# Last expert of a mixture layer: its last two chunks taken half by half of the tokens, its scale and add in turn, and the scaling ahead of it moved forward

## The chip, the cores and the metric

One Trainium2 chip, all 8 cores, the batch of 32 split into 4 sequences a core, with no exchange between cores. The metric is the device time in microseconds of the slowest core. Engines: TensorE (PE; its weight loads are PEld), VectorE (DVE), ScalarE (ACT), GpSimd (POOL), and SyncE (SP), whose queue issues most DMAs.

## What is computed

The reference runs a causal-like convolution over 375 time steps (248 come out), a gated long convolution (attention-like block), and then a mixture of 8 experts. This change lies in the last one. Cut to what matters:

```
gates = softmax(xf @ Wg + bg); the two best experts of 8, renormalised -> combine [token, expert]
hidden = relu(einsum('td,edf->etf', xf, W1) + b1)        # D = 128, F = 512
eout   = einsum('etf,efd->etd', hidden, W2) + b2
out    = einsum('te,etd->td', combine, eout)             # h + out is the result
```

Every expert is computed for every token; combine is zero where an expert was not chosen.

## The kernel before

**Tiles.** A core has 4 sequences of 248 positions, taken in T = 2 turns of 496 tokens (TOK), the tokens along the free axis and the 128 features on the partitions. A turn has 8 experts with FC = 4 chunks of 128 hidden features each, so 64 steps in all (STEPS), numbered j = 0 to 63. Step j works on chunk f = j mod 4 of expert e = (j // 4) mod 8.

**A step.** Each product is made of three matmuls, as values are split into a high and a low part: w_hi by high, w_lo by high, w_hi by low. `up` (lines 772, 773, 776) writes a chunk of the hidden layer to one of two PSUM banks. ScalarE applies relu with bias into `hid` (line 1056) and copies it rounded to `hid_hi` (line 1062, semaphore hid_h). VectorE subtracts, `hid_lo = hid - hid_hi` (line 1454, semaphore hid_l). `down` (lines 794, 795, 816) multiplies by the second weights and sums the four chunks of an expert in PSUM; its last matmul of a chunk raises down_mm. `hid_hi` and `hid_lo` have four buffers, `hid` three.

**An expert's end.** VectorE scales: (sum + b2) times the combine weights, read from PSUM and SBUF, into `scaled` (line 1420, function `scale`). GpSimd adds `scaled` to the residual tile `h2` (line 452, semaphore added), the residual of 128 x 496. `scaled` has two buffers. The combine weights come to `cb` by DMA.

**The order around the change.** Every engine runs its own instructions in the written order, and semaphores tie them. TensorE does `up` of step j and then `down` of step j - 5 in the last steps, and after `up` of step 63 the five remaining `down`: step 59, the last of expert 6, and steps 60 to 63, expert 7. Expert 7 of the second turn is computed in two halves of 248 tokens, each in a PSUM bank of its own (`last_down`, `half_of`): for every chunk three matmuls of half 0, three of half 1 (lines 794, 795, 807). The last matmul of half 0 raises down_half, the last of half 1 raises down_mm.

VectorE does the subtraction of step 62, then `scale` of expert 6, then the subtraction of step 63. Then it scales half 0 and half 1 (line 1471) and adds half 0 and half 1 to the residual itself (line 1476), after a wait for GpSimd's addition of expert 6. SyncE stores each half when half_added is raised (line 333), and the kernel ends when both stores have landed.

Of the kernel before, what the change touches and what calls it, by code (L numbers as in the profile page):

```python
# [14 lines left out]
P = 128  # L15
# [6 lines left out]
T = B // NB  # L22
# [4 lines left out]
NE, FF = 8, 512  # L27
FC = FF // P
# [22 lines left out]
def build(nc, x, start, lagw, uv, uv_first, wo, rows, w1, w2, lag_dft, fwd_parts, inv_parts, out):  # L51
    comb_dram = nc.dram_tensor("comb_dram", [T, NE * GROUPS, HALF], F32).ap()

    with ExitStack() as ctx:
        def sem(name):
            return ctx.enter_context(nc.semaphore(name))
# [88 lines left out]
        EH = NE // 2  # L145
        w2_hi, w2_lo, w2_raw = [None, None], [None, None], [None, None]

        def second_weights(half):
# [31 lines left out]
        NR = 4  # L180
        NH = 3
        hid = [sb(f"hid{r}", [P, TOK]) for r in range(NH)]
        hid_hi = [sb(f"hid_hi{r}", [P, TOK], F32R) for r in range(NR)]
        hid_lo = [sb(f"hid_lo{r}", [P, TOK], F32R) for r in range(NR)]
# [59 lines left out]
        top_steps, route_steps, comb_done, combT, cT_done = (  # L244
            sem(n) for n in ("top_steps", "route_steps", "comb_done", "combT", "cT_done"))
# [4 lines left out]
        up_mm, hid_r, hid_h, hid_l, down_mm = sem("up_mm"), sem("hid_r"), sem("hid_h"), sem("hid_l"), sem("down_mm")  # L250
        scaled_done, added, out_stored = sem("scaled_done"), sem("added"), sem("out_stored")
        down_half, half_added = sem("down_half"), sem("half_added")
# [16 lines left out]
        STEPS = T * NE * FC  # L269

        def half_of(h):

            return slice(LO * h, LO * h + LO)

        def last_down(h):

            return (bank[2 + (NE - 1) % 2], AT)[h][:, half_of(h)]

        def col(c):
            return start_sb[:, c:c + 1]  # L280
# [180 lines left out]
        def _(pe):  # L461
# [6 lines left out]
            def keep_busy(n, at=7, of=busy):  # L468

                for _ in range(n):  # L470
# [7 lines left out]
                      start=True, stop=True).then_inc(z_done, 1)  # L478
# [278 lines left out]
            LAG, MORE = 4, STEPS - 12  # L757
# [20 lines left out]
            def down(t, k):  # L778
                e, f = k // FC, k % FC
                j = NE * FC * t + k  # L780
                if j == 0:
                    pe.wait_ge(odd_used, 2 * B)
                if f == 0:
                    if t == 0 and e < EH:
                        pe.wait_ge(w2_lo_in[e // 2], 16)
                    elif t == 0:
                        pe.wait_ge(w2_lo_done, e - EH + 1)
                    if t > 0 or e >= 2:
                        pe.wait_ge(scaled_done, NE * t + e - 1)
                w = slice(P * f, P * f + P)  # L790
                w_hi, w_lo = w2_hi[e // EH][:, e % EH, w], w2_lo[e // EH][:, e % EH, w]

                def high(o, a):
                    pe.matmul(o, w_hi, a, start=f == 0, stop=False)  # L794
                    pe.matmul(o, w_lo, a, start=False, stop=False)  # L795


                if t == T - 1 and e == NE - 1:

                    if f == 0:  # L800
                        pe.wait_ge(cT_done, T)
                    pe.wait_ge(hid_h, j + 1)
                    for h in range(2):
                        high(last_down(h), hid_hi[k % NR][:, half_of(h)])
                        if h == 0:
                            pe.wait_ge(hid_l, j + 1)
                        mm = pe.matmul(last_down(h), w_hi, hid_lo[k % NR][:, half_of(h)], start=False, stop=f == FC - 1)
                        if h == 1:
                            mm.then_inc(down_mm, 1)
                        elif f == FC - 1:  # L810
                            mm.then_inc(down_half, 1)
                    return
                pe.wait_ge(hid_h, j + 1)
                high(DOWN[e % 2][:, 0:TOK], hid_hi[k % NR][:])
                pe.wait_ge(hid_l, j + 1)
                pe.matmul(DOWN[e % 2][:, 0:TOK], w_hi, hid_lo[k % NR][:], start=False, stop=f == FC - 1  # L816
                          ).then_inc(down_mm, 1)

            for t in range(T):
                for k in range(NE * FC):  # L820
# [20 lines left out]
                    j = NE * FC * t + k  # L841
                    if LAG <= j < MORE:
                        down((j - LAG) // (NE * FC), (j - LAG) % (NE * FC))
                    elif j > MORE:
                        down(t, k - LAG - 1)
            for k in range(NE * FC - LAG - 1, NE * FC):
                down(T - 1, k)

        @block.scalar
        def _(act):  # L850
# [234 lines left out]
        def _(dve):  # L1085
# [242 lines left out]
            def prep_lo(t):  # L1328
                dve.wait_ge(hi2, t + 1)
                dve.tensor_tensor(hl3[t][:, 1], xn2[:], hl3[t][:, 0].bitcast(F32), ALU.subtract).then_inc(lo2, 1)  # L1330

            def prep_top(t):

                dve.wait_ge(gate_mm, t + 1)
                parts = AT[0:HALF, 0:2 * NE * GROUPS].rearrange("p (g k e) -> p g k e", k=2, e=NE)
                bias = start_sb[0:HALF, C_BG:C_BG + NE].unsqueeze(1).to_broadcast([HALF, GROUPS, NE])
                dve.tensor_tensor(lg[:], parts[:, :, 1], bias, ALU.add).then_inc(lg_high, 1)
                dve.wait_ge(lg_high, t + 1)
                dve.tensor_tensor(lg[:], parts[:, :, 0], lg[:], ALU.add).then_inc(lg_done, 1)
                dve.wait_ge(lg_done, t + 1)  # L1340
                for g in range(GROUPS):
                    dve.max(top[:, g], lg[:, g]).then_inc(top_steps, 1)

            def prep_index(t):
                dve.wait_ge(top_steps, 8 * t + GROUPS)
                for g in range(GROUPS):
                    dve.max_index(topi[:, g], top[:, g], lg[:, g]).then_inc(top_steps, 1)
                dve.tensor_tensor(gap[:], top[:, :, 1], top[:, :, 0], ALU.subtract).then_inc(gap_done, 1)
# [33 lines left out]
            for k in range(2):  # L1382

                f = slice(FREQ * k, FREQ * k + FREQ)
# [30 lines left out]
            def scale(t, e):  # L1415
                dve.wait_ge(down_mm, NE * FC * t + FC * e + FC)
                dve.wait_ge(cb_in[e // CE], 16 * t + 16)
                if t > 0 or e >= 2:
                    dve.wait_ge(added, NE * t + e - 1)
                dve.scalar_tensor_tensor(scaled[e % 2][:], bank[2 + e % 2][:, 0:TOK], col(C_B2 + e), cb[:, e],  # L1420
                                         ALU.add, ALU.mult).then_inc(scaled_done, 1)

            for t in range(T):
                for k in range(NE * FC):
                    if t == 0:
                        if k == 0:
                            prep_top(0)
                            prep_index(0)
                        if k == 1:
                            prep_comb(0)  # L1430
                        if k == 2:
                            prep_turn(0)
                        if 9 <= k < 9 + MC:
                            gated(1, k - 9)
                        if k == 15:
                            prep_h2(1)
                        if k == 22:
                            prep_rstd(1)
                        if k == 25:
                            prep_xn(1)  # L1440
                        if k == 27:
                            prep_lo(1)
                        if k == 29:
                            prep_top(1)
                            prep_index(1)
                        if k == 31:
                            prep_comb(1)
                    elif k == 2:
                        prep_turn(1)
                    j = NE * FC * t + k  # L1450
                    dve.wait_ge(hid_h, j + 1)
                    if j >= NR:
                        dve.wait_ge(down_mm, j - NR + 1)
                    dve.tensor_tensor(hid_lo[k % NR][:], hid[j % NH][:], hid_hi[k % NR][:].bitcast(F32), ALU.subtract  # L1454
                                      ).then_inc(hid_l, 1)
                    if k == 7:
                        scale(t, 0)
                    elif k % FC == 3:
                        if k > 7 and j < STEPS - 1:
                            scale(t, k // FC - 1)  # L1460
                        elif t > 0 and k == 3:
                            scale(t - 1, NE - 1)
                    elif j == STEPS - 2:
                        scale(t, NE - 2)

            e = NE - 1
            dve.wait_ge(cb_in[e // CE], 16 * T)
            dve.wait_ge(added, NE * T - 2)
            for h in range(2):
                dve.wait_ge(*((down_half, 1), (down_mm, NE * FC * T))[h])  # L1470
                dve.scalar_tensor_tensor(scaled[e % 2][:, half_of(h)], last_down(h), col(C_B2 + e), cb[:, e, half_of(h)],
                                         ALU.add, ALU.mult).then_inc(scaled_done, 1)
            dve.wait_ge(added, NE * T - 1)
            for h in range(2):
                dve.wait_ge(scaled_done, NE * T + h)
                dve.tensor_tensor(h2[T - 1][:, half_of(h)], h2[T - 1][:, half_of(h)], scaled[e % 2][:, half_of(h)], ALU.add
                                  ).then_inc(half_added, 1)
# [75 lines left out]
```

## Time and profile before

| | us |
|---|---|
| runs (three), median | 167.98 |
| runs, lowest to highest | 167.58 to 168.61 |
| the profiled execution, its own time | 167.61 |
| its span, first to last instruction, slowest core (core 0) | 165.8 |
| spans of the other seven cores | 164.5 to 165.0 |
| TensorE busy | 160.1 |
| VectorE busy | 128.0 |
| ScalarE busy | 127.2 |
| GpSimd busy | 73.9 |

All times of single instructions are counted from the start of core 0's span. A row of the timeline has the start, the duration, the engine, the line and the tiles written and read; a bracket tells how long the engine had been idle before it and what ended the wait. Matmuls overlap: one of 496 columns is recorded with 0.39 us, one of 248 with 0.28 us, while the next one starts sooner than that.

### The profile page before, as it was taken

What the parts mean: (1) busy time and instruction counts of PE and PEld (TensorE: products, weight loads), DVE (VectorE), ACT (ScalarE), POOL (GpSimd) and SP (SyncE); (2) the same over time, 40 slices, a digit from 0 to 9 for tenths busy, and PEclk for the clock granted to TensorE, in tenths of its full rate; (3) what the DMA queues carried; (4) which work ended last, traced back from release to release, by engine and by line L of the source; (5) the groups of instructions that cost most, each with busy time, mean ns of one, the idle gap of its engine ahead of it and who ended that gap; (6) DMA issues with size and microseconds to landing.
All of it is one profiled execution on the core that took longest, in us unless ns stands there. A gap on an engine that the chain in (4) does not pass through costs nothing.

```text
span 165.8 us, 2580 instructions; the slowest of 8 cores (164.5 to 165.8 us)
## 1 busy us (share of the span) xinstructions
PE 160.1 (97%) x814; PEld 132.5 (80%) x814; DVE 128.0 (77%) x261; ACT 127.2 (77%) x232; POOL 73.9 (45%) x71
## 2 busy tenths in 40 slices
PE   7899999999999999899999999999999999999991
PEld 7446798999997898688877878788888888888890
DVE  6887888696999997764794956989886776596763
ACT  3565768999997764868874878697988888899960
POOL 7589502263566872600288275343034321434142
PEclk9999999999999999999999999999999999999999
DMA  5946759999053599743830000000004830000001
GB/s 74 236 162 142 168 105 298 286 250 241 0 93 48 112 236 196 127 83 67 291 138 0 0 2 0 0 0 4 0 4 78 326 149 4 2 0 0 0 0 61
DMA packets 5603, 16.52 MB, mean 100 GB/s; under 512 B 1119, under 2 KB 2017, under 8 KB 5334
## 3 DMA queue, kind: packets, MB, share of 16 engines
q1 hardware_dynamic: 4096, 11.14, 23.7%
q0 software_dynamic: 1488, 5.21, 16.4%
q8 instruction: 6, 0.10, 0.2%
q14 instruction: 7, 0.06, 0.1%
q10 hardware_dynamic: 6, 0.01, 0.0%
HBM read 15.23 MB, written 0.54 MB: 95 GB/s over the span
## 4 chain that ended last, share of the span: by engine, by line
PE 89%; DVE 4%; POOL 2%; DMA 1%; issue 1%; ACT 1%; DVEq 0%
PE ps L795 9%; PE ps L794 9%; PE ps L772 8%; PE ps L776 8%; PE ps L773 8%; PE ps L816 8%; PE ps L651 3%; PE ps L464 3%; PE ps L466 3%; PE ps L465 3%; PE ps L637 3%; PE ps L488 2%; PE ps L638 2%; PE ps L639 2%; PE ps L494 2%; DVE ys L1280 2%
## 5 line engine op out<-in xcount | busy, mean ns | idle before, releaser
L1454 DVE TENSOR_TENSOR hid_lo<-hid,hid_hi 128x496 fp32r<-128x496 f32 x64 | 49.6, 777 | 21.7 <-ACT hid_hi L1062 21.3
L1056 ACT ACTIVATE hid<-ps,start_sb 128x496 f32<-128x496 f32 x64 | 43.1, 674 | 14.8 <-PE ps L776 12.2
L452 POOL TENSOR_TENSOR h<-h,scaled 128x496 f32<-128x496 f32 x15 | 25.1, 1677 | 58.5 <-DVE scaled L1420 58.5
L1062 ACT ACTIVATE hid_hi<-hid 128x496 fp32r<-128x496 f32 x64 | 39.1, 611 | 0.5
L772 PE MATMUL ps<-hl,w_hi 128*128 128x496 f32 x64 | 26.2, 410 | 0.0
L794 PE MATMUL ps<-hid_hi,w_hi 128*128 128x496 f32 (+1 forms) x68 | 25.5, 375 | 0.0
L795 PE MATMUL ps<-hid_hi,w_lo 128*128 128x496 f32 (+1 forms) x68 | 25.4, 374 | 0.0
L776 PE MATMUL ps<-hl,w_hi 128*128 128x496 f32 x64 | 24.9, 390 | 0.0
L773 PE MATMUL ps<-hl,w_lo 128*128 128x496 f32 x64 | 24.7, 387 | 0.0
L816 PE MATMUL ps<-hid_lo,w_hi 128*128 128x496 f32 x60 | 23.2, 386 | 0.0
L637 PE MATMUL ps<-inv_hl,y_hi 124*128 124x248 f32 x48 | 14.5, 302 | 0.6 <-POOL y_lo L418 0.6
L794 PEld LDWEIGHTS ps<-hid_hi,w_hi 128*128 128x128 f32 x68 | 12.8, 188 | 2.3
L795 PEld LDWEIGHTS ps<-hid_hi,w_lo 128*128 128x128 f32 x68 | 12.8, 188 | 2.3
L772 PEld LDWEIGHTS ps<-hl,w_hi 128*128 128x128 f32 x64 | 12.0, 188 | 2.8 <-issue 0.5
L776 PEld LDWEIGHTS ps<-hl,w_hi 128*128 128x128 f32 x64 | 12.0, 188 | 2.7 <-DVE hl L1330 0.4
L773 PEld LDWEIGHTS ps<-hl,w_lo 128*128 128x128 f32 x64 | 12.1, 188 | 2.6 <-issue 0.7
L638 PE MATMUL ps<-inv_hl,y_hi 124*128 124x248 f32 x48 | 13.3, 278 | 0.0
L639 PE MATMUL ps<-inv_hl,y_lo 124*128 124x248 f32 x48 | 13.3, 277 | 0.0
L816 PEld LDWEIGHTS ps<-hid_lo,w_hi 128*128 128x128 f32 x60 | 11.3, 188 | 2.2
L1420 DVE SCALAR_TENSOR_TENSOR scaled<-ps,start_sb,cb 128x496 f32<-128x496 f32 x15 | 10.9, 728 | 1.2 <-DMA cb<-comb_dram 1.2
L637 PEld LDWEIGHTS ps<-inv_hl,y_hi 124*128 124x128 f32 x48 | 9.0, 188 | 1.9 <-POOL y_lo L418 1.3
L418 POOL TENSOR_TENSOR y_lo<-ys,y_hi 124x768 fp32r<-124x768 f32 x4 | 7.6, 1912 | 5.4 <-ACT y_hi L989 4.3
(207 smaller groups left out, 326.9 us busy)
## 6 DMA issues: line engine op xcount, KB each, us to landing
cb<-comb_dram SPq DMA_DIRECT2D x8, 496.0 KB, 7.7
w_lo<-w POOLq DMA_DIRECT2D x6, 512.0 KB, 6.8
w_raw<-w SPq DMA_DIRECT2D x4, 512.0 KB, 7.7
w_raw<-w SPq DMA_DIRECT2D x2, 1024.0 KB, 7.7
inv_hl<-inv_parts POOLq DMA_DIRECT2D x1, 868.0 KB, 9.6
xt<-x_t SPq DMA_DIRECT2D x2, 375.0 KB, 6.6
lag_table<-lag_dft SPq DMA_DIRECT2D x1, 480.5 KB
fwd_hl<-fwd_parts POOLq DMA_DIRECT2D x1, 480.5 KB, 4.9
```

What stands on the lines that cost most here:

```text
L452: pool.tensor_tensor(h2[t][:], h2[t][:], scaled[e % 2][:], ALU.add).then_inc(added, 1)
L637: pe.matmul(o, yh, hi, start=m == 0, stop=False, skip_group_check=True)
L638: pe.matmul(o, yh, lo, start=False, stop=False, skip_group_check=True)
L772: pe.matmul(o, w1_hi[:, e, w], hl3[t][:, 0], start=True, stop=False)
L773: pe.matmul(o, w1_lo[:, e, w], hl3[t][:, 0], start=False, stop=False)
L776: pe.matmul(o, w1_hi[:, e, w], hl3[t][:, 1], start=False, stop=True).then_inc(up_mm, 1)
L794: pe.matmul(o, w_hi, a, start=f == 0, stop=False)
L795: pe.matmul(o, w_lo, a, start=False, stop=False)
L816: pe.matmul(DOWN[e % 2][:, 0:TOK], w_hi, hid_lo[k % NR][:], start=False, stop=f == FC - 1).then_inc(down_mm, 1)
L1056: act.activation(hid[j % NH][:], bank[k % 2][:, 0:TOK], ACT.Relu, bias=col(C_B1 + k)).then_inc(hid_r, 1)
L1062: act.activation(hid_hi[j % NR][:], hid[j % NH][:], ACT.Copy).then_inc(hid_h, 1)
L1454: dve.tensor_tensor(hid_lo[k % NR][:], hid[j % NH][:], hid_hi[k % NR][:].bitcast(F32), ALU.subtract).then_inc(hid_l, 1)
```

## The change

Three edits, all at the end of the second turn.

1. TensorE: the `down` of step 59 is written by itself. Expert 7 gets a function `last_piece(f, h)` with the three matmuls of one chunk and one half. Chunks 0 and 1 go as before, half 0 and half 1 in turn. Then half 0 of chunks 2 and 3, then half 1 of chunks 2 and 3. The waits for scaled_done and for cT_done stand once ahead of all of it.
2. VectorE: `scale` of expert 6 moves from behind the subtraction of step 62 to the place in front of it.
3. VectorE: scale and add of expert 7 are taken in turn, scale of half 0, add of half 0, scale of half 1, add of half 1. The wait for GpSimd's addition of expert 6 so stands in front of the first add and behind the first scale.

```diff
@@ tensor
-                if t == T - 1 and e == NE - 1:
-                    if f == 0:
-                        pe.wait_ge(cT_done, T)
-                    pe.wait_ge(hid_h, j + 1)
-                    for h in range(2):
-                        high(last_down(h), hid_hi[k % NR][:, half_of(h)])
-                        if h == 0:
-                            pe.wait_ge(hid_l, j + 1)
-                        mm = pe.matmul(last_down(h), w_hi, hid_lo[k % NR][:, half_of(h)], start=False, stop=f == FC - 1)
-                        if h == 1:
-                            mm.then_inc(down_mm, 1)
-                        elif f == FC - 1:
-                            mm.then_inc(down_half, 1)
-                    return
...
-            for k in range(NE * FC - LAG - 1, NE * FC):
-                down(T - 1, k)
+            down(T - 1, NE * FC - FC - 1)
+
+            def last_piece(f, h):
+
+                j = STEPS - FC + f
+                w = slice(P * f, P * f + P)
+                w_hi, w_lo, o = w2_hi[1][:, EH - 1, w], w2_lo[1][:, EH - 1, w], last_down(h)
+                pe.wait_ge(hid_h, j + 1)
+                pe.matmul(o, w_hi, hid_hi[j % NR][:, half_of(h)], start=f == 0, stop=False)
+                pe.matmul(o, w_lo, hid_hi[j % NR][:, half_of(h)], start=False, stop=False)
+                pe.wait_ge(hid_l, j + 1)
+                mm = pe.matmul(o, w_hi, hid_lo[j % NR][:, half_of(h)], start=False, stop=f == FC - 1)
+                if h == 1:
+                    mm.then_inc(down_mm, 1)
+                elif f == FC - 1:
+                    mm.then_inc(down_half, 1)
+
+            pe.wait_ge(scaled_done, NE * T - 2)
+            pe.wait_ge(cT_done, T)
+            for f in range(FC - 2):
+                for h in range(2):
+                    last_piece(f, h)
+            for h in range(2):
+                for f in range(FC - 2, FC):
+                    last_piece(f, h)
@@ vector
                     j = NE * FC * t + k
+                    if j == STEPS - 2:
+                        scale(t, NE - 2)
                     dve.wait_ge(hid_h, j + 1)
...
-                    elif j == STEPS - 2:
-                        scale(t, NE - 2)
...
                 dve.scalar_tensor_tensor(scaled[e % 2][:, half_of(h)], last_down(h), col(C_B2 + e), cb[:, e, half_of(h)],
                                          ALU.add, ALU.mult).then_inc(scaled_done, 1)
-            dve.wait_ge(added, NE * T - 1)
-            for h in range(2):
+                dve.wait_ge(added, NE * T - 1)
                 dve.wait_ge(scaled_done, NE * T + h)
                 dve.tensor_tensor(h2[T - 1][:, half_of(h)], h2[T - 1][:, half_of(h)], scaled[e % 2][:, half_of(h)], ALU.add
                                   ).then_inc(half_added, 1)
```

## Rows read from the trace of the kernel before

**Rows 1.** The page: busy us of each engine, share of the span, instructions.

```profile
PE 160.1 (97%) x814; PEld 132.5 (80%) x814; DVE 128.0 (77%) x261; ACT 127.2 (77%) x232; POOL 73.9 (45%) x71
```

**Rows 2.** A stretch: length, busy of PE, PEld, DVE, ACT, POOL, then PEclk, DMA, GB/s.

```profile
159.30:162.30 3.00, 2.92 (x25) 2.72 (x23) 2.19 (x4) 0.82 (x2) 1.36 (x1) 1.00 0.00 0
```

**Rows 3.** The chain that ended last, its end: start, length, what.

```profile
161.92 0.05 DVEq L1470
...
162.02 0.54 DVE scaled L1471 x2
```

**Rows 4.** Timeline, TensorE at the end.

```profile
159.08 0.39 PE L816 MATMUL ps<-hid_lo,w_hi 128*128 128x496 f32 x1
159.30 0.28 PE L794 MATMUL ps<-hid_hi,w_hi 128*128 128x248 f32 x1
...
161.60 0.28 PE L807 MATMUL ps<-hid_lo,w_hi 128*128 128x248 f32 x1
```

**Rows 5.** Timeline, VectorE and GpSimd, one instruction a row.

```profile
156.88 1.74 POOL L452 TENSOR_TENSOR h<-h,scaled 128x496 f32<-128x496 f32 x1 [3.66 <-DVE scaled L1420]
158.18 0.97 DVE L1454 TENSOR_TENSOR hid_lo<-hid,hid_hi 128x496 fp32r<-128x496 f32 x1 [0.68 <-ACT hid_hi L1062]
159.54 0.68 DVE L1454 TENSOR_TENSOR hid_lo<-hid,hid_hi 128x496 fp32r<-128x496 f32 x1 [0.39 <-ACT hid_hi L1062]
160.13 0.73 DVE L1420 SCALAR_TENSOR_TENSOR scaled<-ps,start_sb,cb 128x496 f32<-128x496 f32 x1
160.78 0.66 DVE L1454 TENSOR_TENSOR hid_lo<-hid,hid_hi 128x496 fp32r<-128x496 f32 x1
160.94 1.61 POOL L452 TENSOR_TENSOR h<-h,scaled 128x496 f32<-128x496 f32 x1 [2.32 <-DVE scaled L1420]
162.02 0.48 DVE L1471 SCALAR_TENSOR_TENSOR scaled<-ps,start_sb,cb 128x248 f32<-128x248 f32 x1 [0.58 <-PE ps L807]
162.41 0.47 DVE L1471 SCALAR_TENSOR_TENSOR scaled<-ps,start_sb,cb 128x248 f32<-128x248 f32 x1
162.79 0.41 DVE L1476 TENSOR_TENSOR h<-h,scaled 128x248 f32<-128x248 f32 x1
163.12 0.41 DVE L1476 TENSOR_TENSOR h<-h,scaled 128x248 f32<-128x248 f32 x1
```

**Rows 6.** The store of both halves, line 333: issues, ns min/median/max, first to last start.

```profile
L333 SPq DMA_DIRECT2D out_t<-h x2: 337/384/431, 163.2 to 163.6; - x2
```

**Rows 7.** Timeline, behind the scaling of expert 0 of the second turn.

```profile
130.87 0.67 DVE L1454 TENSOR_TENSOR hid_lo<-hid,hid_hi 128x496 fp32r<-128x496 f32 x1
131.03 1.63 POOL L452 TENSOR_TENSOR h<-h,scaled 128x496 f32<-128x496 f32 x1 [4.35 <-DVE scaled L1420]
131.66 1.54 DVE L1454 TENSOR_TENSOR hid_lo<-hid,hid_hi 128x496 fp32r<-128x496 f32 x1
```

**Rows 8.** Timeline, two SBUF operations of VectorE, one of GpSimd requested between.

```profile
60.82 0.67 DVE L1168 TENSOR_TENSOR spread<-ident,rs_y 124x496 f32<-124x496 f32 x1
61.01 2.17 POOL L418 TENSOR_TENSOR y_lo<-yc,y_hi 124x768 fp32r<-124x768 f32 x1 [1.03 <-ACT y_hi L989]
61.42 2.59 DVE L1280 TENSOR_TENSOR ys<-pr 124x768 f32<-124x768 f32 x1
```

**Rows 9.** Timeline: a matmul that waited for GpSimd; then TensorE in a stretch: length, busy, PEclk, DMA, GB/s.

```profile
67.19 2.12 POOL L418 TENSOR_TENSOR y_lo<-ys,y_hi 124x768 fp32r<-124x768 f32 x1
...
69.37 0.38 PE L637 MATMUL ps<-inv_hl,y_hi 124*128 124x248 f32 x1 [0.64 <-POOL y_lo L418]
69.58 0.28 PE L638 MATMUL ps<-inv_hl,y_hi 124*128 124x248 f32 x1
...
69.00:70.00 1.00, 0.63 (x5) 1.00 0.51 90
```

**Rows 10.** Timeline, two dependent operations of VectorE.

```profile
103.99 0.16 DVE L1317 SCALAR_TENSOR_TENSOR rs_t<-rs_t,rs_v 124x4 f32<-124x4 f32 x1
104.18 1.15 DVE L1319 SCALAR_TENSOR_TENSOR rs_y<-rs_t,rs_y 124x4 f32<-124x4 f32 x1
```

## The prediction

> **What bounds the kernel now.** I read the page's busy list first [rows 1]: TensorE is busy 97% of 165.8 us, and the table by stretches [rows 2] shows it busy 2.92 of the 3.00 us from 159.3 to 162.3, at a granted clock of 1.00, the 2.4 GHz level. It has nothing in the last 3.5 us. So the kernel is a long TensorE line and then a tail, and the change touches only expert 7's matmuls and the tail. The chain of waits [rows 3] gives that tail: the last matmul of half 0, then VectorE's scale of both halves, its add, and the output DMA. The single rows [rows 4, 5] give the same with starts: last full-width matmul of expert 6 ends 159.08 + 0.39 = 159.47; the 24 half matmuls start 0.115 us apart from 159.30 on (the 21st at 161.60); scale of half 0 at 162.02, half 1 at 162.41, add 0 at 162.79, add 1 at 163.12 to 163.53. The output DMAs are issued at 163.2 and 163.6 [rows 6], and both have landed by the span's end, 165.8. In short, the end is set by the moment when VectorE finishes the second add, and that moment hangs on when half 0's last low matmul may run.
>
> **Names.** "low(62)" and "low(63)" are the subtractions hid_lo of the last two chunks, "scale(6)" the scaling of the expert ahead, "pool add" GpSimd's addition of it, s0, a0, s1, a1 the scale and add of the two halves of expert 7. All are in [rows 5].
>
> **Part 1, the TensorE order.** The same 24 half-width matmuls with their weight loads are issued. The first 12 (chunks 60, 61) keep their order. The last 12 go half 0 of chunks 62 and 63, then half 1 of both. Half 0's last matmul so moves from place 21 to place 18: unstalled it would start at 159.30 + 17 x 0.115 = 161.25 instead of 161.60 [rows 4], 0.35 earlier. The moved waits on scaled_done and cT_done cost nothing: scale(5) was over before the pool add at 156.88 [rows 5], and the cT of the second turn before its expert 0 was scaled, which GpSimd adds at 131.03 [rows 7]. The price is that half 0's last matmul needs low(63), and now needs it at 161.25 instead of 161.60, with the six matmuls of half 1 queued behind it.
>
> **Part 2, scale(6) ahead of low(62).** Before: low(62) 159.54, scale(6) 160.13, low(63) 160.78 to 161.44 [rows 5]. Now VectorE, free at 158.18 + 0.97 = 159.15, waits for expert 6's last matmul, 159.47. s0 starts 0.14 behind its matmul (161.60 + 0.28 = 161.88, then 162.02), with its wait on the queue taking 0.05 [rows 3, 4, 5]. scale(6) has two further waits behind the one it blocks on, so I add 0.05 and take 159.65. The bounds are 159.50 (no added delay) and 159.80. low(62), queued behind the waiting scale, starts 0.65 later, as low(63) did behind scale(6) [rows 5]: 160.30, that is 0.76 later than now, ending 160.96. Its matmul of half 0, due at 159.30 + 14 x 0.115 = 160.91 [rows 4], so stands 0.1 and the ones behind it come 0.2 late; that is covered by the longer wait of part 4. ScalarE's last conversion has no wait on either. The gain is that the pool add may start 0.48 earlier, at 160.46.
>
> **Part 3, what the early pool add does to low(63).** This decides the sum. In this trace a VectorE subtraction with two SBUF inputs that starts while GpSimd's add runs ends 0.53 after that add does. low(61) is one: the pool add ends 156.88 + 1.74 = 158.62, it ends 159.15, having taken 0.97 instead of 0.67 [rows 5]. The nearest precedent is expert 0 of the second turn [rows 7]: low at 130.87, pool add 131.03 to 132.66, next low 131.66, which takes 1.54 instead of 0.67 and ends 133.20. Operations that read PSUM are not held: s0 takes 0.48 inside a pool add, s1 0.47 mostly behind it [rows 5]. Before the change the pool add of expert 6 started at 160.94, 0.16 behind low(63), and held nothing that mattered.
>
> Now low(62) starts at 160.30, pool add at 160.46, low(63) about 0.60 behind low(62), at 160.90, inside the pool add. Could low(63), back to back with low(62), still keep GpSimd out? [Rows 8] have that pattern: product 60.82, GpSimd's request at 61.01, the next SBUF operation at 61.42, 0.60 behind the first. GpSimd won, ended 63.18, and the VectorE operation took 2.59. So here. The Trainium skill, page "SBUF — State Buffer", section "Who interferes with whom", speaks against the change: an operation with two SBUF inputs contends with a GpSimd one that reads SBUF, by an exclusive lock, and the order of issue decides who blocks. By that rule the trace agrees with a held low(63).
>
> A pool add ends 1.77 to 1.79 after the start of the low ahead of it [rows 5, 7]: 160.30 + 1.78 = 162.08, against 162.55 now. low(63) ends 0.53 later: 162.61, against 161.44.
>
> **Part 4, TensorE behind it.** A matmul that waited for GpSimd's low part started 0.06 after it (69.31, then 69.37), was recorded 0.38 instead of 0.28, and the next came 0.21 later instead of 0.115 [rows 9]. So half 0's last matmul runs 162.67 to 163.05, and half 1's last starts at 162.67 + 0.21 + 5 x 0.115 = 163.46. That matmul was due at 161.25, so 1.42 us are lost; as part 2 has it come up at about 161.46, the gap itself is 1.2 us.
>
> **Part 5, VectorE in turn.** Now the pairs overlap: starts 0.39, 0.38 and 0.33 apart, ops of 0.48 and 0.41 [rows 5], so s0's start to a1's end is 1.51. In turn, each add waits for its own scale. A dependent step starts 0.03 after the one ahead has ended (103.99 + 0.16 = 104.15, then 104.18) [rows 10]. That gives 0.48 + 0.03, then 0.33 from add to scale, 0.48 + 0.03, and 0.41: 1.76, so 0.25 more. The clock times: s0 at 163.05 + 0.14 = 163.19, a0 163.70 to 164.11, s1 at 164.03 (its matmuls allow 163.88), a1 164.54 to 164.95. The moved wait for the pool add costs nothing, as that ended at 162.08. The Trainium skill, page "VectorE: DVE Perf Modes", section "The DRAIN you can't avoid", says that a semaphore between VectorE operations costs nothing extra. By that sentence the 0.25 would be 0 and the sum 1.12; the overlapping starts of [rows 5] speak against it, and I go by the rows.
>
> **The sum.** a1 ends at 164.95 instead of 163.53: +1.42. The second DMA was issued some 0.07 behind a1, as the queue was still at the first one; with 0.84 between the adds it should be 0.02: -0.05. The landing is as before. Total +1.37 us. The profiled execution took 167.61, so it becomes 168.98. The median of the runs shown is 167.98, 0.37 above it, so my number is 169.3, or +0.8%. A measurement of this kernel can tell about 1% (1.7 us) from no change, so this loss is most likely inside that.
>
> **Rivals.**
> (a) low(63) gets ahead of GpSimd. For it: it is issued 0.05 before low(62) ends. Against: [rows 8]. Then low(63) ends at 160.90 + 0.66 = 161.56, the matmul runs 161.62 to 162.00, s0 162.14. The pool add ends 160.90 + 1.78 = 162.68, a0 162.76, s1 163.09, a1 ends 164.01: +0.48, less 0.05. Time 168.4.
> (b) The other side, not slower: the low part is there when half 0's last matmul comes up, 161.25, and nothing is held. Then s0 starts at 161.53 + 0.14 = 161.67, the pool add is no hindrance at 162.08, and a1 ends 161.67 + 1.76 = 163.43: -0.10, less 0.05, time 167.8. It decides from where low(63) ends by 161.19. Unheld it needs 0.65 + 0.60 + 0.66 = 1.91 after scale(6)'s start, so a start by 159.28. Expert 6's matmul ends at 159.47, by a modelled end, which is all that speaks for it.
> (c) TensorE's clock falls to the 1.2 GHz level in the gap of 1.2 us. The six starts behind the stall then take twice their 0.79, s1 goes from 164.03 to about 164.67, and the total is +2.0: 170.0. Against: the clock stayed 1.00 through the 0.64 us gap of [rows 9], a shorter one.
> (d) low(62) is held too. It starts only 0.16 before GpSimd. Then the pool add need not wait for it and ends at 160.46 + 1.78 - 0.60 = 161.64, low(62) at 162.17, low(63) 0.60 later at 162.77, 0.16 later than in my sum: +1.53, part of the first case's range.
>
> **Chances.** The forecast, with (d): 0.75, its own range 168.7 to 170.0 (scale start 0.15 either way, (d) above, and the 0.4 to 0.6 by which single runs lie off their median). (a) 0.11. (b) 0.06. (c) 0.08. A range of 168.3 to 170.1 leaves out (b) and edges of the rest. Slower by over 1% (above 169.66): (c), and a fifth of the first case, 0.23. Faster by over 1% is out of reach of every case, as even (b) gives 0.1%: 0.02 for the unforeseen. Within 1%: 0.75.
>
> **What would show it.** In the profile after: scale(6) at about 159.65 and ahead of low(62); the pool add from 160.5 to 162.1; low(63) recorded at about 1.7 us instead of 0.66, ending 0.53 behind the pool add; a TensorE gap of 1.2 us, released by hid_lo, ahead of the last matmul of half 0; s0 near 163.2; four VectorE operations in turn over 1.76 us. A low(63) of 0.66 proves me wrong in part 3, and 0.39 from s0 to a0 in part 5. Half clock behind the gap is (c).

## The result, and the profile after

The changed kernel is slower: 168.88 us in the median (168.45 to 169.96, 12 runs) against 167.76 (167.17 to 168.88, 12 runs), a ratio of 1.0072 with a 95% interval of 1.0045 to 1.0100, so 0.75 to 1.7 us. The forecast was 169.3, +0.8%. Executions in which cores ran at a lower granted clock (down to 0.81, and up to 21 us longer) are left out of all times, ratios and spans here, and of the one profiled execution of low_first_one, which is of that kind, only the tail is used, where the clock was 1.00.

The profiled execution of after took 169.46 us. Its span is that of another core than before, and that core was 0.57 us later when the tail began, so the tails are compared from the start of the last full-width matmul, the end of expert 6: 159.08 before [rows 4], 159.65 after. The tails are alike on all eight cores: the second add ends 4.43 to 4.45 us behind that start before, 5.85 to 5.86 after. First the page of after, its head:

```profile
span 167.7 us, 2581 instructions; the slowest of 8 cores (165.6 to 167.7 us)
...
PE 159.0 (95%) x814; PEld 131.2 (78%) x814; DVE 131.0 (78%) x261; ACT 126.7 (76%) x232; POOL 73.2 (44%) x71
```

The number of matmuls and of VectorE instructions is the same as in [rows 1]. VectorE is busy 3 us more with the same 261 instructions: some of them became longer. 1.0 us of it lies in one instruction of the tail; the rest lies in other stretches, on a core that isn't the one of before, and isn't followed here. The timeline of after, VectorE and GpSimd, one instruction a row:

```profile
160.08 0.73 DVE L1428 SCALAR_TENSOR_TENSOR scaled<-ps,start_sb,cb 128x496 f32<-128x496 f32 x1 [0.35 <-PE ps L801]
160.73 0.67 DVE L1464 TENSOR_TENSOR hid_lo<-hid,hid_hi 128x496 fp32r<-128x496 f32 x1
160.89 1.60 POOL L452 TENSOR_TENSOR h<-h,scaled 128x496 f32<-128x496 f32 x1 [1.70 <-DVE scaled L1428]
161.31 1.71 DVE L1464 TENSOR_TENSOR hid_lo<-hid,hid_hi 128x496 fp32r<-128x496 f32 x1
163.60 0.48 DVE L1479 SCALAR_TENSOR_TENSOR scaled<-ps,start_sb,cb 128x248 f32<-128x248 f32 x1 [0.58 <-PE ps L842]
164.18 0.42 DVE L1483 TENSOR_TENSOR h<-h,scaled 128x248 f32<-128x248 f32 x1
164.51 0.47 DVE L1479 SCALAR_TENSOR_TENSOR scaled<-ps,start_sb,cb 128x248 f32<-128x248 f32 x1
165.09 0.42 DVE L1483 TENSOR_TENSOR h<-h,scaled 128x248 f32<-128x248 f32 x1
```

The second subtraction reads 1.71 us where it read 0.66 [rows 5]. It ends at 163.02, 0.53 behind GpSimd's addition (160.89 + 1.60 = 162.49). TensorE in the same stretch:

```profile
159.65 0.39 PE L801 MATMUL ps<-hid_lo,w_hi 128*128 128x496 f32 x1
...
161.48 0.35 PE L842 MATMUL ps<-hid_lo,w_hi 128*128 128x248 f32 x1
161.67 0.28 PE L839 MATMUL ps<-hid_hi,w_hi 128*128 128x248 f32 x1
161.78 0.27 PE L840 MATMUL ps<-hid_hi,w_lo 128*128 128x248 f32 x1
163.07 0.39 PE L842 MATMUL ps<-hid_lo,w_hi 128*128 128x248 f32 x1 [1.02 <-DVE hid_lo L1464]
163.29 0.28 PE L839 MATMUL ps<-hid_hi,w_hi 128*128 128x248 f32 x1
163.41 0.28 PE L840 MATMUL ps<-hid_hi,w_lo 128*128 128x248 f32 x1
...
163.87 0.28 PE L842 MATMUL ps<-hid_lo,w_hi 128*128 128x248 f32 x1
```

Half 0's last matmul came 0.05 behind the subtraction, after 1.02 us in which TensorE did nothing. The bracket names hid_lo as what ended the wait. The matmuls behind it start 0.12 us apart, so the clock stayed at its full level. The stretches say the same (length, busy of PE, PEld, DVE, ACT, POOL, then PEclk, DMA, GB/s):

```profile
162.00:163.00 1.00, 0.06 (x1) 0.00 (x0) 1.00 (x1) 0.00 (x0) 0.49 (x1) 1.00 0.00 0
163.00:164.20 1.20, 1.07 (x7) 0.87 (x7) 0.52 (x3) 0.00 (x0) 0.00 (x0) 1.00 0.00 0
```

The chain that ended last now passes through VectorE's subtractions, which it didn't before [rows 3] (start, length, what):

```profile
160.74 2.29 DVE hid_lo L1464 x2
163.03 0.04 issue
163.07 0.40 PE ps L842
...
163.60 0.49 DVE scaled L1479
...
164.18 0.42 DVE h L1483
164.59 0.40 DVE scaled L1479
...
165.09 0.42 DVE h L1483
```

Counted from the last full-width matmul, the second add ended at 4.45 us before (163.53 - 159.08) and ends at 5.86 after (165.51 - 159.65): +1.41 us.

### The profile page after: what moved, and what is told of

It reads as the page before. It is cut to its first block, busy times and chain, and to the rows that moved or that the text cites. A ratio compares the mean times of both kernels' runs of the same rounds, so it can differ in the third digit from the quotient of the medians.

```text
span 167.7 us, 2581 instructions; the slowest of 8 cores (165.6 to 167.7 us)
## 1 busy us (share of the span) xinstructions
PE 159.0 (95%) x814; PEld 131.2 (78%) x814; DVE 131.0 (78%) x261; ACT 126.7 (76%) x232; POOL 73.2 (44%) x71
## 4 chain that ended last, share of the span: by engine, by line
PE 75%; DMA 10%; DVE 7%; issue 2%; POOL 2%; ACT 1%; SPq 0%; DVEq 0%; ACTq 0%
PE ps L772 7%; PE ps L776 7%; PE ps L773 7%; PE ps L795 7%; PE ps L794 7%; PE ps L801 7%; DMA cb<-comb_dram 5%; DMA xt<-x_t 4%; PE ps L651 3%; PE ps L465 3%; PE ps L464 3%; PE ps L466 3%; PE ps L637 2%; PE ps L638 2%; PE ps L639 2%
## 5 line engine op out<-in xcount | busy, mean ns | idle before, releaser
L1464 DVE TENSOR_TENSOR hid_lo<-hid,hid_hi 128x496 fp32r<-128x496 f32 x64 | 52.3, 823 | 18.1 <-ACT hid_hi L1070 17.9
L794 PE MATMUL ps<-hid_hi,w_hi 128*128 128x496 f32 x60 | 23.4, 389 | 0.2 <-issue 0.2
L795 PE MATMUL ps<-hid_hi,w_lo 128*128 128x496 f32 x60 | 23.2, 387 | 0.0
L794 PEld LDWEIGHTS ps<-hid_hi,w_hi 128*128 128x128 f32 x60 | 11.3, 188 | 2.8 <-issue 0.5
L795 PEld LDWEIGHTS ps<-hid_hi,w_lo 128*128 128x128 f32 x60 | 11.3, 188 | 2.2
```

## The experiments

Theory H: the change is slower because the early scaling releases GpSimd's addition so early that it holds up the last subtraction. Rivals: TensorE's new order alone makes the loss (O); a wait between VectorE operations costs nothing (so the turn is free). The table has all kernels, in us from the start of the last full-width matmul. The column "cores' spans" takes the median of the eight cores' spans in each run, averages it over the runs, and subtracts the same of the kernel before, measured beside it. The last column is the measured ratio of the times to the kernel before.

| kernel | last subtraction ends | GpSimd's addition ends | scale of half 0 starts | second add ends | against before | cores' spans | measured ratio (95%) |
|---|---|---|---|---|---|---|---|
| before | 2.36 | 3.47 | 2.94 | 4.45 | | | |
| after | 3.37 | 2.84 | 3.95 | 5.86 | +1.41 | 1.0 to 1.3 | 1.0072 (1.0045 to 1.0100) |
| scale_only | 3.37 | 2.84 | 3.95 | 5.46 | +1.01 | +1.05 | 1.0065 (1.0025 to 1.0105) |
| order_only | 2.37 | 3.48 | 2.93 | 4.65 | +0.20 | +0.22 | 0.9986 (0.9954 to 1.0019) |
| turn_only | 2.37 | 3.49 | 2.94 | 4.85 | +0.40 | +0.27 | 1.0008 (0.9972 to 1.0043) |
| scale_back | 2.37 | 3.48 | 2.94 | 4.85 | +0.40 | +0.21 | 0.9993 (0.9961 to 1.0026) |
| pool_waits | 2.32 | 3.70 | 2.90 | 5.06 | +0.61 | +0.54 | 1.0045 (1.0012 to 1.0077) |
| pool_one | 2.33 | 1.79 | 2.90 | 4.81 | +0.36 | +0.19 | 1.0027 (0.9997 to 1.0057) |
| low_psum | 2.39 | 2.84 | 2.96 | 4.87 | +0.42 | +0.27 | 1.0026 (0.9992 to 1.0060) |
| pool_half | 2.85 | 2.31 | 3.42 | 5.33 | +0.88 | +0.67 | 1.0070 (1.0025 to 1.0115) |
| low_first | 1.81 | 3.77 | 2.59 | 4.55 | +0.10 | +0.11 | 0.9978 (0.9938 to 1.0019) |
| low_first_one | 1.81 | 2.73 | 2.59 | 4.30 | -0.15 | -0.11 | 0.9995 (0.9956 to 1.0034) |

An interval is some 0.5 to 0.75 us wide to each side; the distances within a trace carry the small differences, and each of them lies inside its interval. Each trace is one execution. The cores' spans are a second witness, over all runs: good to some 0.15 us (scale_only 0.2), they have the sign of the distances and lie at most 0.21 us from them. For the changed kernel the spans of before weren't recorded run by run beside it, so its entry is against those of the three later sets (164.8, 164.8 and 165.1, against 166.1).

**scale_only.** The kernel before, with edit 2 alone:

```diff
+                    if j == STEPS - 2:
+                        scale(t, NE - 2)
                     dve.wait_ge(hid_h, j + 1)
...
-                    elif j == STEPS - 2:
-                        scale(t, NE - 2)
```

> The kernel before with the scaling of expert 6 moved in front of the last two subtractions, nothing else. Theory H (the early addition on GpSimd holds the last subtraction): the last subtraction is recorded with about 1.7 us instead of 0.66 and ends 0.53 us behind the addition; in the old TensorE order only three matmuls stand behind the waiting one, so the second add ends about 1.0 us later than before; the kernel is 1.0 us (0.6%) slower. Rival O (the loss of the change comes from TensorE's new order, which asks for the last low part too early): this edit alone costs nothing, at most 0.2 us.

Measured 1.0065, slower beyond its interval; the second add is 1.01 us later. Its timeline:

```profile
160.33 1.61 POOL L452 TENSOR_TENSOR h<-h,scaled 128x496 f32<-128x496 f32 x1 [1.69 <-DVE scaled L1420]
160.75 1.72 DVE L1456 TENSOR_TENSOR hid_lo<-hid,hid_hi 128x496 fp32r<-128x496 f32 x1
...
162.53 0.38 PE L807 MATMUL ps<-hid_lo,w_hi 128*128 128x248 f32 x1 [0.69 <-DVE hid_lo L1456]
```

In the old TensorE order the same hold appears, 161.94 for GpSimd's end and 162.47 for the subtraction's. So the new order isn't needed for it, and rival O falls.

**order_only.** The kernel before, with TensorE's edit 1 alone.

> The kernel before with TensorE's new order alone. Theory H: the last subtraction takes its usual 0.66 us and ends where it did; TensorE stands some 0.2 us for it, half 1 ends 0.35 us later than before, and the second add ends 0.3 us later: 0.3 us (0.2%) slower at most, hard to tell from no change. Rival O: 1.0 us or more slower.

Measured 0.9986, no change. The scale of half 0 starts as before, at 2.93: the 0.35 us that the order could give is eaten by the wait for the last subtraction (2.37). The scale of half 1 starts 0.59 behind that of half 0 instead of 0.39, as its matmuls now come last, and that is the 0.20.

**turn_only.** The kernel before, with edit 3 alone:

```diff
-            dve.wait_ge(added, NE * T - 1)
-            for h in range(2):
+                dve.wait_ge(added, NE * T - 1)
                 dve.wait_ge(scaled_done, NE * T + h)
```

> The kernel before with scale and add of the halves in turn, nothing else. Theory H, with the terms of the prediction: the first add waits for its scale and for GpSimd's addition, which end at about the same time; start of the first scale to end of the second add is 1.9 us instead of 1.51, so 0.4 us (0.25%) slower. Rival (a wait for a semaphore costs nothing, as the operations drain anyway): the same time as before, and 1.5 us from start to end.

The time is 1.0008, which can't tell 0.25% from nothing. The trace can, and the cores' spans (+0.27) agree in sign:

```profile
162.32 0.48 DVE L1471 SCALAR_TENSOR_TENSOR scaled<-ps,start_sb,cb 128x248 f32<-128x248 f32 x1 [0.57 <-PE ps L807]
162.90 0.42 DVE L1475 TENSOR_TENSOR h<-h,scaled 128x248 f32<-128x248 f32 x1
163.23 0.47 DVE L1471 SCALAR_TENSOR_TENSOR scaled<-ps,start_sb,cb 128x248 f32<-128x248 f32 x1
163.81 0.42 DVE L1475 TENSOR_TENSOR h<-h,scaled 128x248 f32<-128x248 f32 x1
```

Starts are 0.58, 0.33 and 0.58 apart, against 0.39, 0.38 and 0.33 in [rows 5]: 1.91 us from first start to last end instead of 1.51. An add that waits for its scale starts 0.10 us after the scale has ended.

**scale_back.** The changed kernel with edit 2 undone; edits 1 and 3 stay.

> The changed kernel with the scaling of expert 6 put back between the last two subtractions. Theory H: the last subtraction is back to 0.66 us, the TensorE gap to 0.2 us; the second add ends 0.4 us later than in the kernel before, 1.0 us earlier than in the changed one: 0.2% slower than before. Rival O: the loss of the changed kernel stays, 0.7%.

Measured 0.9993, no change. The trace has the last subtraction at 0.67 us and the second add 0.40 later than before, 1.01 earlier than in the changed kernel. Order and turn together cost no more than the turn alone: in turn, half 1's scale comes later than its matmuls anyway. The whole loss so splits into 1.01 us for moving the scaling and 0.40 for the turn.

**pool_waits.** The changed kernel, with one wait added on GpSimd:

```diff
                 pool.wait_ge(scaled_done, NE * t + e + 1)
+                if t == T - 1 and e == NE - 2:
+                    pool.wait_ge(hid_l, STEPS)
```

> The changed kernel, with GpSimd's addition of expert 6 made to wait until the last subtraction is done. A wait is added, no work. Theory H: the last subtraction is recorded with 0.66 us, the TensorE gap ahead of the last matmul of half 0 shrinks from 1.0 us to 0.1 or 0.2, the first add of VectorE then waits for the addition on GpSimd; in all 0.8 us (0.5%) faster than the changed kernel, 0.4 to 0.5 us slower than the kernel before. Rival (the last subtraction is long for another reason, as that two subtractions stand back to back behind the scaling): it stays at 1.7 us and the kernel as slow as the changed one or slower.

Its timeline:

```profile
161.48 0.67 DVE L1466 TENSOR_TENSOR hid_lo<-hid,hid_hi 128x496 fp32r<-128x496 f32 x1
162.06 0.67 DVE L1466 TENSOR_TENSOR hid_lo<-hid,hid_hi 128x496 fp32r<-128x496 f32 x1
162.87 1.24 POOL L454 TENSOR_TENSOR h<-h,scaled 128x496 f32<-128x496 f32 x1 [2.92 <-DVE hid_lo L1466]
...
164.14 0.42 DVE L1485 TENSOR_TENSOR h<-h,scaled 128x248 f32<-128x248 f32 x1 [0.36 <-POOL h L454]
```

Two subtractions back to back behind the scaling take 0.67 each, so that isn't the cause. A kernel with one wait more is 0.80 us faster than the changed one in its trace (5.06 against 5.86). Across the runs its cores' spans are +0.54 against before, where the changed kernel has 1.0 to 1.3; the two ratios alone, 1.0045 and 1.0072, overlap. GpSimd's addition, with no subtraction beside it, takes 1.24, not 1.61; the last section comes back to the difference.

**pool_one.** The changed kernel with that addition cut to 1 column of 496.

> The changed kernel with GpSimd's addition of expert 6 cut to 1 column of 496, so that 495 columns of that sum are left out. Theory H: the last subtraction takes 0.66 us, TensorE hardly stands, the second add ends about 0.3 us later than in the kernel before, which is what is left of the new order and the turn: 0.3 us slower than before, 1.0 us faster than the changed kernel. Rival: no shorter than the changed kernel.

Measured 1.0027, the second add 0.36 later than before. Its timeline:

```profile
160.27 0.67 DVE L1465 TENSOR_TENSOR hid_lo<-hid,hid_hi 128x496 fp32r<-128x496 f32 x1
160.43 0.55 POOL L453 TENSOR_TENSOR h<-h,scaled 128x1 f32<-128x1 f32 x1 [1.70 <-DVE scaled L1429]
160.85 0.67 DVE L1465 TENSOR_TENSOR hid_lo<-hid,hid_hi 128x496 fp32r<-128x496 f32 x1
```

**pool_half.** The same with 248 columns, as a dose.

> The changed kernel with GpSimd's addition of expert 6 cut to 248 of 496 columns, so that half 1 of that sum is left out. Theory H as a dose: the addition takes 0.62 us less, and the last subtraction so ends 0.6 us earlier, still 0.53 behind the addition, recorded with about 1.1 us instead of 1.71; the second add ends 0.6 us earlier than in the changed kernel, 0.85 us later than in the kernel before. Rival (the hold is a fixed cost, not the addition's length): 1.7 us as before.

Its timeline:

```profile
159.63 1.07 POOL L453 TENSOR_TENSOR h<-h,scaled 128x248 f32<-128x248 f32 x1 [1.69 <-DVE scaled L1429]
160.05 1.19 DVE L1465 TENSOR_TENSOR hid_lo<-hid,hid_hi 128x496 fp32r<-128x496 f32 x1
```

GpSimd's end is 160.70, the subtraction's 161.24, 0.54 behind. Half the addition takes 0.53 less (1.07 against 1.60) and shortens the hold by 0.52: the hold follows the addition's length and is no fixed cost. The time ratio of 1.0070 is no lower than the changed kernel's, but its interval reaches from 0.4 to 1.9 us, so this verdict rests on the trace, and on the cores' spans, +0.67 here.

**low_psum.** The changed kernel, the last subtraction reading its first operand from PSUM:

```diff
-                    dve.tensor_tensor(hid_lo[k % NR][:], hid[j % NH][:], hid_hi[k % NR][:].bitcast(F32), ALU.subtract
-                                      ).then_inc(hid_l, 1)
+                    if j == STEPS - 1:
+                        dve.scalar_tensor_tensor(hid_lo[k % NR][:], bank[k % 2][:, 0:TOK], col(C_B1 + k),
+                                                 hid_hi[k % NR][:].bitcast(F32), ALU.add, ALU.subtract
+                                                 ).then_inc(hid_l, 1)
+                    else:
+                        dve.tensor_tensor(hid_lo[k % NR][:], hid[j % NH][:], hid_hi[k % NR][:].bitcast(F32), ALU.subtract
+                                          ).then_inc(hid_l, 1)
```

> The changed kernel with the last subtraction reading one operand from PSUM instead of SBUF: (sum + bias) minus the rounded copy, with the relu of that one low part left out. GpSimd's addition runs as in the changed kernel. Theory H in its narrow form (two SBUF inputs are what makes VectorE wait): it takes 0.73 us inside the addition on GpSimd, TensorE stands 0.1 to 0.2 us, and the kernel is 0.4 us slower than before, 0.9 faster than the changed one. Rival (VectorE waits for GpSimd whatever it reads): it is held, 1.7 us, and nothing is gained.

Its timeline:

```profile
160.45 1.60 POOL L452 TENSOR_TENSOR h<-h,scaled 128x496 f32<-128x496 f32 x1 [1.69 <-DVE scaled L1428]
160.87 0.73 DVE L1465 SCALAR_TENSOR_TENSOR hid_lo<-ps,start_sb,hid_hi 128x496 fp32r<-128x496 f32 x1
```

This is the sharpest test. GpSimd's addition runs for the same 1.60 us, VectorE's operation starts in its middle and isn't held: 0.73 us, the length of a scaling of the same width. The edit also changes the kind of operation, from tensor_tensor to scalar_tensor_tensor. That this isn't what frees it can be read in the kernel before: the second operation of [rows 10], line 1319, is a scalar_tensor_tensor with two tensors in SBUF, and it took 1.15 us for 4 columns beside this one of GpSimd, ending 0.03 behind it (105.33 against 105.30):

```profile
104.01 1.29 POOL L404 TENSOR_TENSOR w_lo<-w_raw,w_hi 128x512 fp32r<-128x512 f32 x1
```

What holds VectorE is the second operand in SBUF. The Trainium skill, page "SBUF — State Buffer", section "Who interferes with whom", says that a VectorE operation with two SBUF inputs contends with a GpSimd one that reads SBUF, and that one with at most one SBUF input, outside the two-port modes, doesn't. By that rule the traces of low_psum and scale_only agree: 0.73 us unheld, 1.72 held.

**low_first.** To see what the new order was worth: TensorE's order as changed, scaling of expert 6 behind both subtractions, scales and adds in pairs as before. The scaling stands behind the loop (VectorE's part, against the kernel before):

```diff
-                    elif j == STEPS - 2:
-                        scale(t, NE - 2)
+            scale(T - 1, NE - 2)
```

> TensorE's new order as in the change; the scaling of expert 6 behind both last subtractions instead of in front of them; both scales, then both adds, as in the kernel before. Theory H: the last subtraction ends before GpSimd's addition starts and is not held, TensorE does not stand, and the first scale starts 0.35 us earlier than in the kernel before; but the addition on GpSimd, now started 0.7 us later and alone, ends 3.75 us behind the last full-width matmul, and the first add waits for it: the second add ends 0.1 us later than in the kernel before. No change within 0.1%. Rival (the order alone is worth its 0.35 us): 0.35 us faster.

Measured 0.9978, no change. Its timeline:

```profile
161.08 1.24 POOL L452 TENSOR_TENSOR h<-h,scaled 128x496 f32<-128x496 f32 x1 [2.99 <-DVE scaled L1428]
161.14 0.48 DVE L1478 SCALAR_TENSOR_TENSOR scaled<-ps,start_sb,cb 128x248 f32<-128x248 f32 x1
161.72 0.48 DVE L1478 SCALAR_TENSOR_TENSOR scaled<-ps,start_sb,cb 128x248 f32<-128x248 f32 x1
162.36 0.42 DVE L1483 TENSOR_TENSOR h<-h,scaled 128x248 f32<-128x248 f32 x1 [0.16 <-POOL h L452]
```

Here the order shows its gain: the scale of half 0 starts at 2.59 instead of 2.94, 0.35 earlier. The gain stops at the next wait, GpSimd's addition, which the late scaling has pushed to 3.77.

**low_first_one.** The same with that addition cut to 1 column.

> As low_first, with GpSimd's addition of expert 6 cut to 1 column of 496, so that 495 columns of that sum are left out: what the order could give if that addition cost nothing. Theory H: the first add starts when VectorE is free, the second add is held back by half 1's matmuls, and ends 0.03 us earlier than in the kernel before: still no change. Rival: 0.35 us or more faster.

Measured 0.9995, no change. The second add ends 0.15 us earlier than before, not 0.03: half 1's scale started 0.31 behind the start of its last matmul, where I had used the 0.42 seen at half 0. So even with GpSimd's addition out of the way, the order has 0.15 us in it, 0.1% of the kernel: the interval of the ratio can't tell that from nothing, and the cores' spans (-0.11) barely. No version that beats the kernel before came out of this.

## Why the prediction was right in the main, and which of its terms missed

**Part 3, the hold,** decided the sum, and it is shown from several sides: it comes with the moved scaling alone (scale_only), goes with one added wait (pool_waits) or an operand in PSUM (low_psum), and its length follows the addition's (pool_half). Forecast: subtraction ends 0.53 behind GpSimd; measured 0.53. GpSimd went ahead of the second of two back-to-back subtractions, as in [rows 8]; rival (a) is out, and (d) too, as the first subtraction took 0.67.

**Part 2, the start of the scaling,** was mis-sized. I put it 0.18 us behind the end of the last full-width matmul for its three waits; measured 0.04 (159.65 + 0.39 = 160.04, then 160.08; the matmul's end is a modelled one). Waits whose condition has long been met added nothing that the trace shows. All of parts 2 to 4 so came 0.14 to 0.16 earlier: the scale of half 0 at 3.95 and not at 4.11. Half 0's wait in chunk 62, forecast at 0.1 with 0.2 for what followed, was smaller too: 161.48 to 161.67, 0.19 instead of 0.115.

**Part 4** held: 0.05 from the subtraction to the matmul (0.06 forecast), 0.39 recorded for it (0.38), 0.22 to the next start (0.21). The gap was recorded with 1.02 us; I had counted 1.2 from the moment the matmul was due. The clock stayed at 1.00 through it, so (c) is out.

**Part 5, the turn,** was mis-sized the other way: 1.91 us instead of 1.76, as a dependent step starts 0.10 behind the one ahead and not 0.03. I had taken the 0.03 from operations of 4 columns [rows 10]; why wide ones need 0.10 no run shows. It is the wait and not the alternation: the first add of [rows 5], whose scale had ended, starts 0.38 behind the scale in front of it, while one that waits for that scale starts 0.58 behind. The sentence of the Trainium skill, page "VectorE: DVE Perf Modes", section "The DRAIN you can't avoid", that a semaphore between such operations costs nothing extra, measured there on copies, isn't borne out here: turn_only has the same four operations with waits between them and takes 0.40 us more than [rows 5]. That the medians differ by 1.12, the sum by that sentence, is chance: the traces have +1.41 at the second add.

The two sizes, -0.16 and +0.15, cancelled: +1.41 at the second add against +1.42 forecast. The sum was better than its terms, and that is luck. The store behaved as forecast: issued 0.02 behind the add, landing in 1.7 to 1.8 us. The measured +1.12 us between medians has an interval of 0.75 to 1.7, and the forecast +1.37 lies in it. The median of 168.88 is 0.42 below my 169.3: 0.22 is the starting point (167.98 in three runs, 167.76 in twelve) and the rest the distance. Rival (b), not slower, needed a start of the scaling that the last full-width matmul rules out: 0.43 behind its start in the trace, while (b) wanted 0.20.

## What to carry to other kernels

Moving work forward on VectorE also moves forward what it releases on GpSimd, and a GpSimd operation in front of a VectorE one with two SBUF operands costs VectorE about what is left of its length (a hold of 1.04 us here): write down what starts next on GpSimd before moving a scaling past a subtraction. Taking scale and add in turn on one engine costs 0.2 us a pair against doing the independent ones side by side, and the earlier first store, by 0.18 us in turn_only, bought nothing here, as the second one ends the kernel. When an instruction grows longer in the profile with the same work, look at what the other engine was doing when it started.

## What the runs showed that I had not expected

GpSimd waits too. Its addition of 496 columns takes 1.24 us with no subtraction beside it (pool_waits, low_first) and 1.60 to 1.62 when a subtraction has started 0.16 ahead; with one column it takes 0.55 behind a subtraction (pool_one) and 0.19 without in this row of low_first_one:

```profile
166.42 0.19 POOL L453 TENSOR_TENSOR h<-h,scaled 128x1 f32<-128x1 f32 x1 [2.99 <-DVE scaled L1429]
```

Both times 0.36 us are added, whatever the width, so it is a wait behind the subtraction and not a slower addition.

A matmul that has waited delays its followers once more: its successor starts 0.22 us behind it instead of 0.115 (163.07, then 163.29), so such a stall of TensorE costs 0.1 us on top of its length.
